# GNN attention and mixture of experts on one core: the shared expert moved into the attention loop

## Chip, cores and metric

The kernel runs on one core of one Trainium2 chip. The metric is the device time of one execution in microseconds (us). Several executions of the kernel before gave a median of 1062.84 us (1062.75 to 1064.11). One more execution was profiled; all rows of this document come from such profiled executions.

## The reference, cut to what matters

Input `x` is 128 graphs of 64 nodes with 256 features, float32; that is 8192 rows. Two blocks follow one another, each with a layer norm ahead of it and a residual behind it.

```python
Wh = h @ W;  e = leaky_relu(Wh@a1 [:, None] + Wh@a2 [None, :]);  e = where(adj == 0, -1e9, e)
x  = x + elu(softmax(e) @ Wh)                       # graph attention, h = layernorm(x)
logits = xf @ gate_w.T                              # xf = layernorm(x), 8 experts
topk_w, idx = top_k(logits, 2); topk_w = softmax(topk_w)
routed = sum over the two experts of topk_w * (silu(xf @ w1[e].T) @ w2[e].T)   # hidden width 512
shared = silu(xf @ sg_gate.T) * (xf @ sg_up.T) @ sg_down.T                     # the shared expert
x  = x + routed + shared
```

## The kernel before, in words

The program has three stages, each a block of five instruction streams (TensorE, ScalarE, VectorE, GpSimd, SyncE for DMA) that order themselves by semaphores. All streams have to end one block before the next begins. Inside a stream the order is fixed as written: an instruction that waits holds everything behind it on its engine.

**Attention (`part_a`)** works on 16 groups of 512 rows (four tiles of 128 rows). It is software pipelined: the body `i` of the loop works on group `i+3` (first layer norm, transposed columns `xnT`), `i+2` (product with `W`, `wh_tile`, four tiles), `i+1` (scores, mask, softmax), `i` (attention times `Wh`, elu, residual `x2`, statistics of the second norm), `i-1` (second norm `xn2`, its transpose `xn2T`, the logits of the router) and `i-2` (choice of two experts, place of each row in its expert's region, and eight indirect DMAs on GpSimd that scatter the rows into DRAM, `scatter`). GpSimd also computes the reciprocal roots for both norms (`layer_norm`, four small instructions each). The groups' `x2` and the transposed columns `xn2T` are stored to DRAM (lines 289 and 292). Most PSUM tensors have two buffers: `ps_W`, `ps_Z` and `ps_T` take two banks each.

**The shared expert (`part_c`)** comes next and works again on 16 groups of 512 rows. It reads `xn2T` and `x2` back. Every float32 operand of its products is split in a high part (a cast to a rounded format) and a low part (operand minus high part), and three products replace one: high-high, low-high, high-low. The columns are split by ScalarE (line 1161) and VectorE (line 1195). For each of four blocks `b` of the hidden width `up_product` issues six matmuls of 512 columns for the gate and six for the up product (line 1240); ScalarE takes Silu of the gate (line 1175), VectorE multiplies (1218), ScalarE casts (1180), VectorE makes the low part (1220). `down` then issues 48 matmuls of 256 columns in two halves (line 1258), and VectorE adds `x2` (1210). During its first 40 us GpSimd splits the eight experts' second weights (lines 1148 and 1150), and SyncE loads the first weights.

**The routed experts (`part_b`)** run over 71 tiles of 256 gathered rows, each for one expert, with split operands as well; GpSimd adds each tile's result to the output with indirect DMAs (line 914).

The code below is what the change touches.

Of the kernel before, what the change touches and what calls it, by code (L numbers as in the profile page):

```python
# [16 lines left out]
ALU = mybir.AluOpType  # L17
# [8 lines left out]
P = 128  # L26
EPS = 1e-5
SLOPE = 0.2
MASK = -1e30
# [38 lines left out]
def gat_moe(nc, x, adj, W, a, gate_wT, experts, shared, out):  # L68
# [18 lines left out]
    x2_dram = nc.dram_tensor("x2_rows", [T, D], F32, kind="Internal").ap()  # L87
    xT_dram = nc.dram_tensor("xn2_cols", [P, NG, KD, TG], F32, kind="Internal").ap()

    with ExitStack() as top:  # L90
# [7 lines left out]
        w_lo = keep("w_lo", [P, E * WC], F32R)  # L98
# [3 lines left out]
        w2_loaded = [sem(f"w2_loaded_{n}") for n in range(E)]  # L102
# [5 lines left out]
        xT = keep("xT", [P, 2, KD, TG])  # L108
        s_loaded = sem("s_loaded")
        xT_loaded = (sem("xT_loaded_even"), sem("xT_loaded_odd"))  # L110
# [7 lines left out]
def part_a(nc, top, sem, v):  # L118
# [6 lines left out]
    w_lo, w2_loaded, experts, s_raw, s_loaded, shared = (v[k] for k in ("w_lo", "w2_loaded", "experts", "s_raw", "s_loaded", "shared"))  # L125
    out = v["out"]
    regions, x2_dram, xT_dram, xT, xT_loaded = (v[k] for k in ("regions", "x2_dram", "xT_dram", "xT", "xT_loaded"))
# [3 lines left out]
    with ExitStack() as ctx:  # L131
# [3 lines left out]
        def psum(name, shape):  # L135
# [24 lines left out]
        wa_tmp = sb("wa_tmp", [P, D])  # L160
# [18 lines left out]
        xnT = sb("xnT", [P, 2, KD, TG])  # L179
# [3 lines left out]
        leaky = sb("leaky", [P, GT, N])  # L183
        mask = sb("mask", [P, GT, N])
        masked = sb("masked", [P, GT, N])
        centred = sb("centred", [P, GT, N])
# [8 lines left out]
        x2 = sb("x2", [P, 2, GT, D])  # L195
# [7 lines left out]
        xn2T = sb("xn2T", [P, 2, KD, TG])  # L203
# [16 lines left out]
        offset_step = sb("offset_step", [P, E])  # L220
        pad_row = sb("pad_row", [P, E], I32)
        big = [sb(f"big{i}", [P, NB * E]) for i in range(2)]
        tab = sb("tab", [P, 4, NB])

        ps_T = psum("ps_T", [P, KD, TG])
        ps_W = psum("ps_W", [P, 2, 512])
        ps_E = psum("ps_E", [P, 512])
        ps_P = psum("ps_P", [P, GT, P])
        ps_Z = psum("ps_Z", [P, 2, 2 * D])
# [9 lines left out]
                 "c_stats1 c_softmax c_probs c_elu c_rank c_pos c_mid c_ln1 c_ln2 c_setup c_psetup dve_held pool_held")  # L239
        S = {n: sem(n) for n in names.split()}  # L240
        for n in "a_xin a_again a_adjin x2_stored xT_stored scattered".split():
# [3 lines left out]
        x2_g = x2_dram.rearrange("(g t p) d -> p g t d", p=P, t=GT)  # L245
# [7 lines left out]
        def rounds(eng, body):  # L253

            for i in range(-3, 4):
                body(i, i % 4)
            with eng.Fori(0, (NG - 8) // 4) as n:
                for u in range(4):  # L260
                    body(n * 4 + (4 + u), u)
            for i in range(NG - 4, NG + 2):
                body(i, i % 4)

        @block.sync
        def _(sp):
# [9 lines left out]

            def body(i, slot):
# [9 lines left out]
                if inside(i - 1, NG):  # L287
                    sp.wait_ge(S["xn2T_copied"], i)
                    sp.dma_start(one(xT_dram, i - 1), xn2T[:, 1 - par]).then_inc(S["xT_stored"][1 - par], 32)
                if inside(i, NG):  # L290
                    sp.wait_ge(S["mv2_ready"], i + 1)
                    sp.dma_start(one(x2_g, i), x2[:, par]).then_inc(S["x2_stored"][par], 32)
                if inside(i + 2, NG) and inside(i, NG):

                    sp.dma_start(x_again[:, par], one(x_g, i + 2)).then_inc(S["a_again"][par], 32)

            rounds(sp, body)

            for g in range(2):
                sp.wait_ge(S["xT_stored"][g], 32)  # L300
                sp.dma_start(xT[:, g], xT_dram[:, g]).then_inc(xT_loaded[g], 32)

            sp.wait_ge(S["pad_ready"], 1)
            for e in range(E):
                first = sp.value_load(pad_row[0:1, e:e + 1], min_val=0, max_val=E * REG - BT)
                sp.dma_start(regions[bass.ds(first, BT), :].rearrange("(t p) d -> p t d", p=P), zero_rows[:]).then_inc(S["padded"], 16)
            sp.dma_start(regions[E * REG:E * REG + BT, :].rearrange("(t p) d -> p t d", p=P), zero_rows[:]).then_inc(S["padded"], 16)
            sp.dma_start(out[T:T + BT, :].rearrange("(t p) d -> p t d", p=P), zero_rows[:, :, 0:D]).then_inc(S["padded"], 16)
            for e in range(E):
                sp.dma_start(w_lo[:, e * WC:(e + 1) * WC].bitcast(F32), experts[:, e, WC:2 * WC]).then_inc(w2_loaded[e], 16)  # L310
            sp.wait_ge(S["padded"], 16 * (E + 2))
            for par in range(2):
                sp.wait_ge(S["x2_stored"][par], through(NG - 2 + par, par, 16))
                sp.wait_ge(S["xT_stored"][par], through(NG - 2 + par, par, 16))

        @block.gpsimd
        def _(pool):
# [56 lines left out]
            def body(i, slot):  # L374
# [14 lines left out]
                if inside(i - 2, NG):  # L389

                    scatter((slot + 2) % 4, par, range(BEFORE_NORM, 2 * GT))

# [5 lines left out]
        def _(act):  # L398
            def normed(g, par, dst, src, rstd, shift, ln_ready, ready, tiles=range(GT)):
                act.wait_ge(S[ln_ready], g + 1)  # L400
                for t in tiles:
                    last = act.activation(dst[:, t, 0:D], src[:, par, t], ACT.Identity,
# [4 lines left out]
            def keep_wh(g, par, t):  # L407
                act.wait_ge(S["wh_ready"], g * GT + (t + 1))
# [912 lines left out]
```

## Time and profile before

| | us |
|---|---|
| median of the runs | 1062.84 |
| the profiled execution's own time | 1064.25 |
| its span in the trace | 1062.6 |
| attention, all streams, until the shared expert's first instruction | 0 to 322.9 |
| shared expert, until the last output addition | 322.9 to 602.0 |
| routed experts, from the first load of rows | 606.15 to 1062.6 |
| TensorE busy | 914.5 |

How to read it: an engine's busy time in a stretch is what its instructions took there. Times of matmuls overlap, since they are pipelined: the distance between two starts is shorter than one instruction's duration, so a group's cost is read from starts. "PEclk" is the clock granted to TensorE as a share of its full speed: 1.00 is 2.4 GHz, 0.50 is 1.2 GHz. In the rows, POOL is GpSimd, DVE is VectorE, ACT is ScalarE, PE is TensorE's matmuls and SPq is the queue from which SyncE issues DMAs.

### The profile page before, as it was taken

To read this page: it belongs to the slowest core of one execution; us is meant where nothing else is said; L and a number is where in the kernel's file an instruction comes from. 1 tells how busy PE (TensorE), PEld (TensorE's weight loads), DVE (VectorE), ACT (ScalarE), POOL (GpSimd) and SP (SyncE) were. 2 spreads that over 40 slices of the span, in tenths; PEclk is the share of its full clock that TensorE was granted. 3 is DMA by queue.
4 is the path that set the end of the run, shared out by engine and by line. 5 is a ranking of instruction groups with operands and counts; after the bars stand their busy time and mean duration, and the time that the engine had idled before them with its cause. 6 is when DMAs were issued, how large, how long until landed. Compare 5 with 4: busy or idle time off the path is not lost. (4 is left out here: it accounts for less than half of the span.)

```text
span 1062.6 us, 21686 instructions
## 1 busy us (share of the span) xinstructions
PE 914.5 (86%) x6348; PEld 845.3 (80%) x6349; DVE 653.1 (61%) x1471; ACT 516.0 (49%) x912; POOL 456.2 (43%) x456
## 2 busy tenths in 40 slices
PE   3787787777505999999999699999999999999994
PEld 3566666666404888888888699999999999999994
DVE  3787877867447745454454366666666666666662
ACT  3665556554303333333333156656656656666561
POOL 2247777777658400000000025545545545445554
PEclk9988979877557999999999899999999999999998
DMA  6356666555496533323232235554554555545543
GB/s 207 95 189 205 195 214 204 194 191 169 146 233 223 167 131 116 99 79 99 81 97 75 71 74 85 97 86 80 96 85 82 95 84 86 93 82 92 89 61 40
DMA packets 106971, 129.81 MB, mean 122 GB/s; under 512 B 16304, under 2 KB 96432, under 8 KB 106800
## 3 DMA queue, kind: packets, MB, share of 16 engines
q1 hardware_dynamic: 80336, 93.30, 29.6%
q0 software_dynamic: 26592, 36.00, 18.6%
q8 instruction: 20, 0.33, 0.1%
q14 instruction: 23, 0.19, 0.1%
HBM read 65.41 MB, written 63.85 MB: 122 GB/s over the span
## 5 line engine op out<-in xcount | busy, mean ns | idle before, releaser
L914 POOL DMA_INDIRECT out_rows<-y_sb,rows x142 | 222.2, 1565 | 477.7 <-DVE y_sb L1006 425.3
L1054 PE MATMUL ps_Y<-w_hi,hT_hi 128*128 x568 | 164.9, 290 | 0.1
L937 ACT ACTIVATE hid<-ps_H 128x512 f32<-128x512 f32 x142 | 85.2, 600 | 164.1 <-PE ps_H L1034 163.0
L1034 PE MATMUL ps_H<-xT_hi,up_hi 128*128 128x256 f32 x568 | 159.6, 281 | 2.9 <-DVE xT_lo L991 2.9
L1054 PE MATMUL ps_Y<-w_lo,hT_hi 128*128 x568 | 160.0, 282 | 0.0
L1034 PE MATMUL ps_H<-xT_lo,up_hi 128*128 128x256 f32 x568 | 159.7, 281 | 0.0
L1034 PE MATMUL ps_H<-xT_hi,up_lo 128*128 128x256 f32 x568 | 159.4, 281 | 0.0
L1054 PE MATMUL ps_Y<-w_hi,hT_lo 128*128 x568 | 159.1, 280 | 0.0
L370 POOL DMA_INDIRECT regions<-xn,scatter_row x128 | 132.5, 1036 | 57.0 <-issue 44.8
L974 DVE TENSOR_TENSOR hT_lo<-hid,hT_hi 128x512 fp32r<-128x512 f32 x142 | 97.6, 687 | 90.4 <-ACT hT_hi L944 90.4
L1034 PEld LDWEIGHTS ps_H<-xT_hi,up_hi 128*128 128x128 f32 x568 | 107.8, 190 | 3.5 <-DVE xT_lo L991 3.5
L1054 PEld LDWEIGHTS ps_Y<-w_hi,hT_hi 128*128 128x128 f32 x568 | 107.5, 189 | 0.3 <-issue 0.3
L1034 PEld LDWEIGHTS ps_H<-xT_lo,up_hi 128*128 128x128 f32 x568 | 107.4, 189 | 0.0
L1034 PEld LDWEIGHTS ps_H<-xT_hi,up_lo 128*128 128x128 f32 x568 | 107.2, 189 | 0.0
L1054 PEld LDWEIGHTS ps_Y<-w_lo,hT_hi 128*128 128x128 f32 x568 | 106.9, 188 | 0.0
L1054 PEld LDWEIGHTS ps_Y<-w_hi,hT_lo 128*128 128x128 f32 x568 | 106.8, 188 | 0.0
L980 DVE TENSOR_TENSOR up_lo<-up_raw,up_hi 128x1024 fp32r<-128x1024 f32 x71 | 87.0, 1225 | 25.7 <-ACT up_hi L930 25.7
L1180 ACT CAST hidT_h<-hidT 128x512 fp32r<-128x512 f32 x64 | 39.7, 620 | 107.6 <-DVE hidT L1218 107.6
L944 ACT CAST hT_hi<-hid 128x512 fp32r<-128x512 f32 x142 | 89.0, 627 | 2.3
L1218 DVE TENSOR_TENSOR hidT<-ps_U,gate 128x512 f32<-128x512 f32 x64 | 44.1, 690 | 66.4 <-PE ps_U L1240 66.4
L1220 DVE TENSOR_TENSOR hidT_l<-hidT,hidT_h 128x512 fp32r<-128x512 f32 x64 | 54.9, 858 | 44.7 <-ACT hidT_h L1180 44.7
L1240 PE MATMUL ps_G<-xT_h,s_hi 128*128 128x512 f32 x128 | 50.9, 398 | 35.4 <-DVE xT_l L1195 35.4
(170 smaller groups left out, 2108.0 us busy)
## 6 DMA issues: line engine op xcount, KB each, us to landing
rows<-regions SPq DMA_DIRECT2D x71, 265.0 KB
x_sb<-in_x SPq DMA_DIRECT2D x16, 512.0 KB
x_again<-in_x SPq DMA_DIRECT2D x16, 512.0 KB
x_rows<-x SPq DMA_DIRECT2D x16, 512.0 KB
xn_cols<-xn2T SPq DMA_DIRECT2D x16, 512.0 KB
xT<-xn_cols SPq DMA_DIRECT2D x16, 512.0 KB
x_in<-x_rows SPq DMA_DIRECT2D x16, 512.0 KB
out_rows<-out_sb SPq DMA_DIRECT2D x16, 512.0 KB
```

The source lines that it names most:

```text
L370: pool.indirect_dma_start(out=regions, out_offset=bass.IndirectOffsetOnAxis(ap=scatter_row[:, par, c:c + 1], axis=0), in_=xn2[:, slot, c % ...
L914: pool.indirect_dma_start(out=out, out_offset=bass.IndirectOffsetOnAxis(ap=rows[:, slot, t, D + E:DX].bitcast(U32), axis=0), in_=y_sb[:, s ...
L937: act.activation(hid[:, ks], ps_H[:, ks], ACT.Silu).then_inc(S["silu_ready"], 1)
L944: act.copy(hT_hi[:, par, ks], hid[:, ks]).then_inc(S["hhi_ready"], 1)
L974: dve.tensor_tensor(hT_lo[:, par, ks], hid[:, ks], hT_hi[:, par, ks].bitcast(F32), ALU.subtract).then_inc(S["hlo_ready"], 1)
L980: dve.tensor_tensor(up_lo[:, par], up_raw[:, bass.ds(base, WC)], up_hi[:, par].bitcast(F32), ALU.subtract).then_inc(S["uplo_ready"], 1)
L1034: last = pe.matmul(ps_H[:, b], lhs[:, par, col], rhs[:, par, k], start=(n == 0), stop=(n == 3 * KD - 1))
L1054: last = pe.matmul(ps_Y[:, t, 0:D], lhs[:, 1 - par, k, t * P:(t + 1) * P], rhs[:, bass.ds(base + k * D, D)], start=(n == 0), stop=(n == 3 ...
L1180: act.copy(hidT_h[:, par, b], hidT[:, b % 2]).then_inc(S["hhi_ready"], 1)
L1218: dve.tensor_tensor(hidT[:, b % 2], ps_U[:, b % 2], gate[:, b % 2], ALU.mult).then_inc(S["hid_ready"], 1)
L1220: dve.tensor_tensor(hidT_l[:, par, b], hidT[:, b % 2], hidT_h[:, par, b].bitcast(F32), ALU.subtract).then_inc(S["hlo_ready"], 1)
L1240: last = pe.matmul(dst, lhs[:, m, col], rhs[:, par, k], start=(n == 0), stop=(n == 3 * KD - 1))
```

## The change

The shared expert's stage is gone as a stage of its own, and its work for group `i-2` (gate and up products, hidden) and `i-3` (down product) is put into the body `i` of the attention loop, which gets one more round at its end (bodies -3 to 18). What follows from it:

- `xn2T` and `x2` are no longer stored to DRAM and read back; `x2` keeps four groups on chip, and the output rows are stored from it.
- GpSimd makes both parts of the transposed columns, at the end of its body, behind the eight scatters and both norms: a cast of 128x1024 and a subtraction of 128x1024.
- `ps_T`, `ps_W`, `ps_Z` go from two banks to one each, and `ps_G`, `ps_U`, `ps_D` get one bank each; `xnT`, `xn2T` and the hidden parts have one buffer.
- ScalarE takes Exp and Silu in the same body.
- The order within each stream is written anew. On VectorE `out_half(R, 0)`, which frees `ps_D` for the second half of `down`, stands behind `stats_and_choice`.
- The second weights of the routed experts are loaded and split at the start of `part_b` (the first expert's are loaded early), and TensorE waits for that split in its first tiles.

The diff, cut to its core:

```diff
-        part_a(nc, top, sem, locals())
-        w_hi = keep("w_hi", [P, E * WC], F32R)
-        part_c(nc, top, sem, locals())
         part_b(nc, top, sem, locals())
...
-        ps_T = psum("ps_T", [P, KD, TG])
-        ps_W = psum("ps_W", [P, 2, 512])
+        ps_T = psum("ps_T", [P, TG])
+        ps_W = psum("ps_W", [P, 512])
-        ps_Z = psum("ps_Z", [P, 2, 2 * D])
+        ps_Z = psum("ps_Z", [P, 2 * D])
+        ps_G = psum("ps_G", [P, TG])
+        ps_U = psum("ps_U", [P, TG])
+        ps_D = psum("ps_D", [P, 2, D])
...
# GpSimd, end of body i (after both norms and the eight scatters)
+                if inside(i - 1, NG):
+                    pool.wait_ge(S["xn2T_copied"], i * 2)
+                    wait_if(pool, S["up_ready"], (i - 2) * KH)
+                    pool.tensor_copy(xT_h[:, 1 - par], xn2T[:]).then_inc(S["xhi_ready"], 1)
+                    pool.wait_ge(S["xhi_ready"], i)
+                    pool.tensor_tensor(xT_l[:, 1 - par], xn2T[:], xT_h[:, 1 - par].bitcast(F32), ALU.subtract).then_inc(S["xlo_ready"], 1)
...
# TensorE
+            def gate_and_up(F, par, b):
+                if b == 0:
+                    pe.wait_ge(S["xlo_ready"], F + 1)
+                wait_if(pe, S["silu_ready"], F * KH + b)
+                up_product(ps_G[:], 0, par, b).then_inc(S["gate_ready"], 1)
+                wait_if(pe, S["hid_ready"], F * KH + b)
+                up_product(ps_U[:], 1, par, b).then_inc(S["up_ready"], 1)
+            def down(R, h):
+                wait_if(pe, S["out_ready"], R * 2 + h)
...
+                        if h == 0 and t == 0:
+                            pe.wait_ge(S["hlo_ready"], R * KH + (k + 1))
...
# TensorE, body i in order: scores(i+1), attend(i, 0), down(i-3, 0), attend(i, 1), wh_tile(i+2, 0),
#   down(i-3, 1), prefixes(i-2), wh_tile 1, turn(xn2, 0), gate_and_up(i-2, 0), turn(xn2, 1),
#   gate_and_up 1, transposes of the probabilities, wh_tile 2, logits(i-1), gate_and_up 2,
#   wh_tile 3, turn(xn, 0), gate_and_up 3, turn(xn, 1)
# ScalarE, body i in order: elu_exp(i, 0), normed(xn2), elu_exp(i, 1), Exp of the logits, wh 0,
#   Exp of the scores, wh 1, xn2T 0, silu 0, xn2T 1, hid_high 0, silu 1, probsT, hid_high 1, wh 2,
#   normed(xn), silu 2, wh 3, hid_high 2, xnT 0, silu 3, xnT 1, hid_high 3
...
# VectorE, body i
+                if hasY:
+                    scores(Y, 1 - par)
+                if hasY:
+                    softmax_step(Y, 1)
+                if hasV:
+                    relu(V, par, 0)
+                if hasY:
+                    softmax_step(Y, 2)
+                if hasV:
+                    x2_half(V, slot, 0)
+                if hasY:
+                    softmax_step(Y, 3)
+                if hasU or hasZ:
+                    stats_and_choice(U, Z, 1 - par, hasU, hasZ)
+                if hasY:
+                    softmax_step(Y, 4)
+                if hasR:
+                    out_half(R, (slot + 1) % 4, 0)
+                if hasV:
+                    relu(V, par, 1)
+                    x2_half(V, slot, 1)
                 if hasZ:
                     place(Z, par, zslot, 0)
+                if hasR:
+                    out_half(R, (slot + 1) % 4, 1)
                 if hasZ:
                     place(Z, par, zslot, 1)
+                if hasY:
+                    softmax_out(Y)
                 if hasZ:
                     place(Z, par, zslot, 2)
+                    place(Z, par, zslot, 3)
+                    place(Z, par, zslot, 4)
+                    hidden(Z, 0)
+                if hasV:
+                    stats2_of(V, par, slot)
                 if hasZ:
+                    hid_low(Z, 0)
+                    hidden(Z, 1)
+                    hid_low(Z, 1)
+                    hidden(Z, 2)
+                    hid_low(Z, 2)
+                if hasX:
+                    diag(X, par)
                 if hasZ:
+                    hidden(Z, 3)
+                    hid_low(Z, 3)
...
# part_b: SyncE loads the second weights of experts 1 to 7 behind the rows of the first three tiles;
# GpSimd splits expert 0 first, experts 1 to 5 one by one ahead of its bodies -1 to 3, then 6 and 7
+            for e in range(1, E):
+                sp.dma_start(w_lo[:, e * WC:(e + 1) * WC].bitcast(F32), experts[:, e, WC:2 * WC]).then_inc(S["w2_loaded"][e], 16)
+                pool.tensor_copy(w_hi[:, c], src).then_inc(S["w2_hi"], 1)
+                pool.tensor_tensor(w_lo[:, c], src, w_hi[:, c].bitcast(F32), ALU.subtract).then_inc(S["w_split"], 1)
# TensorE, before the second product of each of the first twelve tiles
+                    if waiting:
+                        pe.wait_ge(S["w_split"], pe.value_load(tile_num[0:1, bass.ds(j - 1, 1)], min_val=1, max_val=E))
```

## Rows read from the trace of the kernel before

**Rows 1.** The page: busy us of each engine, share, instructions.

```profile
PE 914.5 (86%) x6348; PEld 845.3 (80%) x6349; DVE 653.1 (61%) x1471; ACT 516.0 (49%) x912; POOL 456.2 (43%) x456
```

**Rows 2.** Busy time by stage, granted clock, DMA share, GB/s.

```profile
6.00:318.00 312.00, 209.24 (x1120) 173.10 (x1120) 218.92 (x858) 152.30 (x336) 195.49 (x272) 0.81 0.60 187
...
380.00:590.00 210.00, 210.00 (x1209) 185.74 (x1208) 100.11 (x138) 71.12 (x113) 0.00 (x0) 1.00 0.30 95
...
611.00:1049.00 438.00, 434.90 (x3688) 434.25 (x3688) 283.49 (x425) 265.67 (x424) 217.20 (x139) 1.00 0.50 84
```

**Rows 3.** Line 499, two matmuls a group: ns, first and last start.

```profile
L499 PE MATMUL ps_P<-ej_diag,same_graph x32: 379/454/767, 24.6 to 251.6; 128*128 128x256 f32 x32
```

**Rows 4.** Order of time, TensorE, one attention round: start, duration.

```profile
195.34 1.09 PE L526 MATMUL ps_T<-ident,xn 128*128 128x128 f32 x8 [0.84 <-ACT xn L402]
...
197.63 1.92 PE L536 MATMUL ps_E<-gw,xn2T 128*128 128x8 f32 x16 [0.32 <-ACT xn2T L440]
...
203.53 0.67 PE L499 MATMUL ps_P<-ej_diag,same_graph 128*128 128x256 f32 x2 [1.31 <-ACT probsT L466]
...
204.03 1.89 PE L507 MATMUL ps_Z<-wh,probsT 128*128 128x256 f32 x8
```

**Rows 5.** Order of time, VectorE, the same stretch.

```profile
201.70 0.18 DVE L627 COPY stash<-ps_E 128x32 f32<-128x32 f32 x1
...
205.24 0.38 DVE L660 BATCH_NORM_AGGREGATE mv<-stats 128x2 f32<-128x6 f32 x4
...
206.05 0.68 DVE L710 SCALAR_TENSOR_TENSOR relu_x<-ps_Z,x_again 128x512 f32<-128x512 f32 x1
```

**Rows 6.** Order of time, GpSimd, the same stretch.

```profile
199.41 1.08 POOL L370 DMA_INDIRECT regions<-xn,scatter_row  x1 [0.88 <-POOL xn L382]
...
205.64 0.23 POOL L357 TENSOR_SCALAR var_eps<-mv 128x4 f32<-128x4 f32 x1
...
208.61 1.13 POOL L370 DMA_INDIRECT regions<-xn,scatter_row  x1 [0.45 <-issue]
```

**Rows 7.** Line 1195, once a group, 348 to 590 us.

```profile
L1195 DVE TENSOR_TENSOR xT_l<-xT,xT_h x14: 1211/1225/1227, 358.2 to 570.0; 128x1024 fp32r<-128x1024 f32 x14
```

**Rows 8.** Shared expert, by form: busy us, mean ns, idle before.

```profile
L1240 PE MATMUL ps_U<-xT_h,s_hi 128*128 128x512 f32 x102 | 39.7, 389 | 0.0
...
L1218 DVE TENSOR_TENSOR hidT<-ps_U,gate 128x512 f32<-128x512 f32 x51 | 35.3, 692 | 62.7 <-PE ps_U L1240 62.7
L1220 DVE TENSOR_TENSOR hidT_l<-hidT,hidT_h 128x512 fp32r<-128x512 f32 x50 | 34.6, 693 | 35.1 <-ACT hidT_h L1180 35.1
L1180 ACT CAST hidT_h<-hidT 128x512 fp32r<-128x512 f32 x50 | 31.0, 620 | 77.5 <-DVE hidT L1218 77.5
L1175 ACT ACTIVATE gate<-ps_G 128x512 f32<-128x512 f32 x51 | 30.5, 598 | 63.4 <-PE ps_G L1240 63.4
```

**Rows 9.** Order of time, ScalarE, at the shared expert's start.

```profile
326.84 1.28 ACT L1175 ACT_TABLE_LOAD   x1
```

**Rows 10.** Order of time, GpSimd, 318 to 346 us.

```profile
322.95 1.04 POOL L1148 CAST w_hi<-w_lo 128x1024 fp32r<-128x1024 f32 x1 [10.31 <-POOLq L131]
...
338.76 2.42 POOL L1150 TENSOR_TENSOR w_lo<-w_lo,w_hi 128x1024 fp32r<-128x1024 f32 x1
```

**Rows 11.** Order of time, VectorE, 318 to 346 us.

```profile
339.07 2.65 DVE L1220 TENSOR_TENSOR hidT_l<-hidT,hidT_h 128x512 fp32r<-128x512 f32 x1 [0.69 <-ACT hidT_h L1180]
```

**Rows 12.** Single microseconds around the last stage, columns of rows 2.

```profile
605.00:606.00 1.00, 0.00 (x0) 0.00 (x0) 0.00 (x0) 0.00 (x0) 0.00 (x0) 0.50 0.00 0
...
614.00:615.00 1.00, 1.00 (x7) 1.00 (x6) 0.00 (x0) 0.66 (x2) 0.00 (x0) 0.50 0.79 170
...
616.00:617.00 1.00, 0.61 (x6) 0.37 (x4) 0.29 (x1) 0.79 (x2) 0.00 (x0) 1.00 0.03 10
```

**Rows 13.** Order of time, end of the shared expert to the experts.

```profile
601.27 0.69 DVE L1210 SCALAR_TENSOR_TENSOR out_sb<-ps_D,x_in 128x512 f32<-128x512 f32 x1 [2.09 <-PE ps_D L1258]
...
606.15 3.33 SPq L882 DMA_DIRECT2D rows<-regions  x3
```

More of the change, by code:

```diff
@@ L307, in _ @@
[L307 to L310, printed above, removed]
+                if inside(i - 3, NG):
+                    sp.wait_ge(S["out_ready"], (i - 2) * 2)
+                    sp.dma_start(one(out_g, i - 3), x2[:, (slot + 1) % 4]).then_inc(S["stored"][1 - par], 32)
@@ new lines, in silu, with hid_high @@
+            def silu(F, b):
+                act.wait_ge(S["gate_ready"], F * KH + (b + 1))
+                wait_if(act, S["hid_ready"], F * KH + (b - 1))
+                act.activation(gate[:, b % 2], ps_G[:], ACT.Silu).then_inc(S["silu_ready"], 1)
+            def hid_high(F, b):
+                act.wait_ge(S["hid_ready"], F * KH + (b + 1))
+                if b == 0:
+                    wait_if(act, S["down_ready"], F * 2)
+                act.copy(hidT_h[:, b], hidT[:, b % 2]).then_inc(S["hhi_ready"], 1)
@@ L490, in wh_tile, with attend, turn @@
                 last.then_inc(S["wh_ready"], 1)
+            def attend(V, par, h):
+                wait_if(pe, S["relu_ready"], V * 2 + h)
+                for n in range(2):
+                    t = 2 * h + n
+                    last = pe.matmul(ps_Z[:, n * D:(n + 1) * D], probsT[:, t], wh[:, par, t, 0:D], start=True, stop=True)
+                last.then_inc(S["z_ready"], 1)
+            def turn(src, k, ready):
+                for t in range(GT):
+                    last = pe.transpose(ps_T[:, t * P:(t + 1) * P], src[:, t, k * P:(k + 1) * P], ident[:])
+                last.then_inc(S[ready], 1)
@@ new lines, in down @@
+            def down(R, h):
+                wait_if(pe, S["out_ready"], R * 2 + h)
+                for t in range(2):
+                    n = 0
+                    for k in range(KH):
+                        if h == 0 and t == 0:
+                            pe.wait_ge(S["hlo_ready"], R * KH + (k + 1))
+                        col = slice((2 * h + t) * P, (2 * h + t + 1) * P)
+                        for lhs, rhs in ((hidT_h, s_hi), (hidT_l, s_hi), (hidT_h, s_lo)):
+                            last = pe.matmul(ps_D[:, t], lhs[:, k, col], rhs[:, 2, k * D:(k + 1) * D],
+                                             start=(n == 0), stop=(n == 3 * KH - 1))
+                            n += 1
+                last.then_inc(S["down_ready"], 1)
@@ L502, in body @@
                     pe.wait_ge(S["probsT_copied"], V + 1)
[L503 to L510 removed]
+                    attend(V, par, 0)
+                if hasR:
+                    down(R, 0)
+                if hasV:
+                    attend(V, par, 1)
                 if isinstance(i, int) and i == -2:
@@ new lines, in stats2_of @@
+            def stats2_of(V, par, slot):
+                ce = Chain(dve, S["c_elu"], V * GT)
+                dve.wait_ge(S["x2_ready"], V * 2 + 2)
+                for t in range(GT):
+                    ce.step(dve.bn_stats(stats2[:, t], x2[:, slot, t]))
+                ce.wait()
+                wait_if(dve, S["ln2_ready"], V - 1)
+                hold(dve, S["dve_held"])
+                for t in range(GT):
+                    last = dve.bn_aggr(mv2[:, par, t], stats2[:, t])
+                last.then_inc(S["mv2_ready"], 1)
@@ L917, in body @@
                 hold(pool, S["issued"])
-            steps(pool, body)
+            split_down(0)
+            for j in range(-1, 4):
+                body(j, j % 8)
+            for e in range(6, E):
+                split_down(e)
+            with pool.Fori(0, LOOPS) as n:
+                for u in range(8):
+                    body(n * 8 + (4 + u), (4 + u) % 8)
+            for j in range(4 + 8 * LOOPS, NB + 1):
+                body(j, j % 8)
             for par in range(2):
```

624 lines of the change are left out of this document (254 added, 370 removed).

## Prediction

> **What bounds the kernel now.** I read the busy line of the page first, then the table by stage. TensorE is busy for 914.5 of 1062.6 us [rows 1], but not evenly [rows 2]: in the shared expert (380 to 590) and the routed experts (611 to 1049) it has almost no gap and the full clock, 1.00; in attention it is busy 209.2 of 312 us at a mean clock of 0.81. So the last two stages are as long as their matmuls, and attention is not. The line of the scores tells what sets attention's pace: 16 groups from 24.6 to 251.6 us, 15 distances, 15.1 us a round [rows 3]. GpSimd fills that round: five scatters take 199.41 to 205.64, a norm about 2.7 with the gap behind it, to the next scatter at 208.61 [rows 6]; eight scatters at 1.25 and two norms at 2.5 make 15.0. The shared expert needs 16.3 us a group: 14 instructions of line 1195 from 358.2 to 570.0, 13 distances [rows 7]. Serial, a group costs 15.1 + 16.3 = 31.4 us. The change puts both in one round, so the question is how long that round is.
>
> **TensorE's own work in it.** From attention, at full clock: scores 0.6, attention 1.9, product with W 1.9 (the shape of line 507 but for two columns), two transposes at 1.1, logits 1.9 [rows 4], the probabilities' transposes 0.6 (half a transpose of eight), prefixes about 0.4 (my estimate from their place between these rows): 9.6 in starts. From the shared expert 16.3, of which a block of gate and up is 2.7 (twelve matmuls of 512 columns, twice the starts of 256) and each half of down 2.7. Together 25.9 us. If nothing waited, a round would save 5.5.
>
> **What waits.** I lay out a full round from the start of the scores at 0; durations on VectorE are from starts.
> TensorE: scores, attend 0, down half 0, attend 1, W tile 0: 0.6 + 0.95 + 2.7 + 0.95 + 0.5 = 5.7. Then down half 1 waits for `ps_D`, now one bank, to be read by `out_half(R, 0)`.
> VectorE: the previous round ends late. The last up product ends 0.5 ahead of the scores (one turn is behind it); hidden 0.7, ScalarE's copy and cast 1.2 [rows 8], low part 0.7, so VectorE is free at 2.0. Mask, score, leaky 1.0; relu needs Exp, and ScalarE is free at 1.3, loads a table (1.28 [rows 9]) and takes 0.6: 3.2. Relu 0.6, masked and half of x2 1.1, row maximum 0.3, `stats_and_choice` 3.9 (stash at 201.70 to the last aggregate at 205.6 [rows 5]), centred 0.4, out half 0.7 (the shape of relu [rows 5]): 10.2. TensorE stands from 5.7 to 10.2, 4.5 us, and the round is 25.9 + 4.5 = 30.4. I looked for a second stall behind it: prefixes to the last turn follow without one, each hidden block being read within 1 us.
> GpSimd: after down half 1 (12.9) come prefixes 0.45, place 0 0.35, out half 0.65, place 1 0.5, softmax out 1.5, places 2 to 4 1.0; rows are placed at 17.4. Five scatters 6.2, a norm 2.7, three scatters 4.0: the cast starts at 30.3, the end of the round. It takes 1.04 [rows 10], then the subtraction 2.4, up to 3.5 of the next round. VectorE wants its own last subtraction at 1.3. In the shared expert's first 40 us, where GpSimd ran the same two instructions of this size, that subtraction took 2.65 instead of 0.69 [rows 8, 11]: it was held until GpSimd's ended. Here it would start at 3.5, end at 4.2, and the chain to the out half ends at 12.2 (the 0.2 lost at Exp is absorbed): TensorE stands 6.5, the round is 32.4. Bounds of the hold: 0, if the phase is off by 3 us, and 3.4, if cast and subtraction both fall in the chain. I take 2.0 because the phase follows itself: the placing of rows comes behind down half 1, and so moves with the stall. The Trainium skill (SBUF — State Buffer, "Who interferes with whom") says that VectorE with two SBUF inputs and GpSimd reading SBUF exclude each other for a whole instruction; the trace agrees with its 2.65.
> Clock: at the last stage's start, 4 us after the last matmul, the clock was 0.50, and after 611 it took until 615 to 616 of matmuls to be 1.00 again [rows 12, 13]. A stall of 6.5 us in each round should end the same way, so down half 1 and what follows run some 3.8 us at 1.2 GHz and lose half, 1.9. Bounds 0 and 3.3 (attention's mean clock of 0.81 [rows 2] over 17 us). The round: 34.3 us.
> ScalarE loads a table twice a round, 2.6 us, on 9.5 + 4.9 us of work in a round of 34; only the load ahead of Exp lies in the chain, and with the hold it is covered by it. The Trainium skill (ScalarE: Activation LUTs, "What ACT_TABLE_LOAD costs") gives 1.28 for the load and 1.38 more for draining, 2.66 a switch; the row shows the 1.28, no row the rest. By it Exp would end 1.4 later: nothing with the hold, some 17 us over twelve rounds without.
>
> **The sum.** Round 0 starts at 37 (34.5 before, plus 2.5 for single banks while the pipeline fills). Round 0 is 18: a plain attention round and three weight casts and subtractions, 3 us of them bare; this work opened the old stage too. Round 1 16. Round 2, without down, 27. Rounds 3 to 12 343. Rounds 13 to 15, where first norm, W product and scores drop out, 33 + 31 + 27 = 91. Rounds 16 to 18: 20 + 17.5 + 7.5 = 45. End at 577, against 601.2 before, where the last out addition starts [rows 13]: 24 us gained. The 5 us to the first load of rows [rows 13] stay: last store, barrier.
> DRAM traffic falls by four 512 KB transfers a group; at a DMA share of 0.60 [rows 2] it bounded nothing, so I give it nothing. SyncE's stream now waits for relu ahead of `x_again` and for out ahead of the store, two rounds before either is needed. The scatters stay 15 of GpSimd's 18.5 us a round.
> Routed experts: the second weights' load (seven times 512 KB) comes behind three loads of rows and ahead of the fourth. At attention's 187 GB/s [rows 2] the 4.7 MB up to the fourth tile's rows take 25 us, and TensorE turns to them some 21 us after the start: 0 to 4. GpSimd's eight splits, 3.5 each, come ahead of its first adds; the adds are late by up to two tiles, which `y_sb`'s four slots just cover. VectorE is 65% busy there and is held up to 2.4 us in each of eight tiles, on the path for part of them. Together I take 5, bounds 0 and 15. Split expert 0 adds about 1 of this.
> So 1064.25 - 24 + 5 = 1045.2 in the profiled execution's terms; the median of the runs is 1.4 lower: **1044 us**.
>
> **The rivals.**
> *Near the matmuls.* If GpSimd's instructions miss VectorE's chain and the clock holds, the round is 30.4: 3.9 less in some twelve rounds, 997. For it: in attention TensorE is idle a third of the time and still has 0.81 [rows 2]. Against: a gap of 4.5 us is as long as the 4 us that ended at 0.50 [rows 12]. If VectorE's order also cost nothing (25.9) it would be near 950, where I see no reason. Chance 0.25.
> *Slower, by round trips on single banks.* Gate b+1 waits for Silu b in `ps_G`; Silu b stands behind the cast of hidden b-1 on ScalarE, which waits for a product that on VectorE stands behind `place` and the second norm's statistics. In the old stage with two banks hidden had 62.7 us of slack in 51 blocks [rows 8], so it costs nothing there; with one bank each lateness reaches TensorE at once. At 0.9 us in each of four blocks the round is 38: 1044 + 3.7 x 12 = 1088. It decides from a round of 34.3 + 19/12 = 35.9 on, that is 0.4 a block. Against: my layout finds hidden 0 at 17.4 against an up product ending at 17.0. Chance 0.26.
> *The last stage pays more*: late rows and late adds take 15, not 5: 1054. Chance 0.05.
> *GpSimd doesn't do its part in time.* The columns' low part ends at 3.5 in the next round and is wanted at about 15, so this gives no change of the forecast; it would decide only beyond a delay of 11 us. Chance 0.02, with a time near 1100.
>
> **How the numbers follow.** The forecast has 0.42: its own range 1018 to 1068, two microseconds a round either way. Holding eight of ten cases over these means 992 to 1086. Slower by over 0.2% (2 us, about what a measurement of this kernel can tell): the single banks, the late columns and the upper end of the forecast's own: 0.30. Faster 0.67, within 0.2% 0.03.
>
> **What would show it.** The score line repeats every 34 us in the loop; TensorE's largest idle is ahead of `ps_D`, about 6.5 us, ended by VectorE's out half; the granted clock is 0.50 behind it. VectorE's last low part, or mask and leaky, takes over 2 us next to GpSimd's subtraction. There are two table loads a round. The first load of rows is near 582. I am wrong if the score line is at 30 or below, if the idle is spread over the four gate blocks, or if the last stage is over 15 us longer.

## The result, and the profile after

The changed kernel takes 1070.72 us (median of five runs, 1070.17 to 1072.92) against 1064.11 us for the kernel before on the same chip: a ratio of 1.0061, interval 1.0039 to 1.0083. It is 0.6% slower, where 1.9% faster was forecast. The profiled execution has a span of 1070.3 us at a mean granted clock of 0.944.

The page of the changed kernel, busy time by engine (as [rows 1]):

```profile
PE 915.3 (86%) x6348; PEld 842.1 (79%) x6349; DVE 657.1 (61%) x1455; ACT 543.4 (51%) x926; POOL 514.9 (48%) x488
```

Busy time by stretch (columns of [rows 2]): one round of the loop, rounds 14 to 18, the joint between the loop and the experts, the experts.

```profile
308.60:342.60 34.00, 29.04 (x168) 25.14 (x167) 20.77 (x62) 16.95 (x31) 16.16 (x20) 0.95 0.25 82
474.00:592.60 118.60, 95.69 (x558) 84.34 (x556) 65.55 (x157) 43.55 (x69) 51.95 (x53) 0.93 0.15 52
593.00:611.60 18.60, 0.00 (x0) 0.00 (x0) 8.32 (x33) 0.00 (x0) 0.88 (x1) 0.59 0.65 202
611.60:1056.00 444.40, 435.10 (x3692) 433.33 (x3692) 299.72 (x426) 267.39 (x426) 251.46 (x155) 0.99 0.53 93
```

The score line as in [rows 3] (ns, first and last start):

```profile
L603 PE MATMUL ps_P<-ej_diag,same_graph x32: 377/380/635, 27.5 to 474.0; 128*128 128x256 f32 x32
```

One round in order of time on TensorE (start, duration, in brackets the idle time before and what ended it); half 0 of `down` starts at 309.72, half 1 at 319.66:

```profile
308.61 0.60 PE L603 MATMUL ps_P<-ej_diag,same_graph 128*128 128x256 f32 x2
...
312.06 0.38 PE L591 MATMUL ps_D<-s_hi,hidT_h 128*128 128x256 f32 x1 [0.92 <-DVE hidT_l L839]
...
319.66 0.44 PE L591 MATMUL ps_D<-s_hi,hidT_h 128*128 128x256 f32 x1 [3.81 <-DVE x L827]
319.89 0.41 PE L591 MATMUL ps_D<-s_hi,hidT_l 128*128 128x256 f32 x1
...
324.13 0.19 PE L533 MATMUL ps_E<-chosen,before 128*128 128x32 bf16 x1
...
329.33 0.50 PE L566 MATMUL ps_G<-xT_h,s_hi 128*128 128x512 f32 x1 [0.22 <-ACT gate L451]
...
342.62 0.60 PE L603 MATMUL ps_P<-ej_diag,same_graph 128*128 128x256 f32 x2
```

The same round on VectorE, GpSimd and ScalarE:

```profile
309.95 2.06 DVE L839 TENSOR_TENSOR hidT_l<-hidT,hidT_h 128x512 fp32r<-128x512 f32 x1 [0.82 <-ACT hidT_h L458]
...
311.93 0.28 DVE L844 TENSOR_SCALAR mask<-adj_sb 128x256 f32<-128x256 int32 x1
...
312.92 0.68 DVE L811 SCALAR_TENSOR_TENSOR relu_x<-ps_Z,x_again 128x512 f32<-128x512 f32 x1
...
318.92 0.68 DVE L827 SCALAR_TENSOR_TENSOR x<-ps_D,x 128x512 f32<-128x512 f32 x1
...
307.95 1.05 POOL L402 CAST xT_h<-xn2T 128x1024 fp32r<-128x1024 f32 x1
309.08 2.37 POOL L404 TENSOR_TENSOR xT_l<-xn2T,xT_h 128x1024 fp32r<-128x1024 f32 x1
...
309.93 1.28 ACT L424 ACT_TABLE_LOAD   x1
311.23 0.60 ACT L424 ACTIVATE exp_z<-ps_Z 128x512 f32<-128x512 f32 x1
```

The round is 34.0 us, from 308.61 to 342.62, and its largest gap is where it was forecast: TensorE stands 3.81 us ahead of `ps_D`, until VectorE's output half. Behind the gap the products of half 1 start 0.21 us apart instead of 0.12 for about 3.5 us, so its 24 products take 4.47 us. The clock in single microseconds (columns of [rows 12]) fell to 0.50, and was 1.00 again in the microsecond that begins 4.3 us after the restart:

```profile
320.00:321.00 1.00, 1.00 (x7) 1.00 (x7) 0.89 (x2) 0.00 (x0) 0.91 (x2) 0.50 0.56 129
324.00:325.00 1.00, 1.00 (x14) 0.90 (x13) 0.41 (x3) 0.00 (x0) 0.00 (x0) 1.00 0.00 0
```

So the loop came out near what was said of it, and round 14 starts at 474.0, where the terms of the sum also add up to 474. That exact agreement is luck: round 0 starts at 42.1 instead of 37 (why is open), and rounds 3 to 12 (340.1 instead of 343) and 13 (30 instead of 33) give it back. The time was lost behind it, in two places. The first is rounds 16 and 17, which the sum had counted at 20 and 17.5 us. By TensorE's first starts in rounds 16, 17 and 18 (532.67, 560.01 and 584.23) they took 27.3 and 24.2. Both of TensorE's waits for VectorE, for the low part and for the output half, stay in them. The rows are those of TensorE, and then those of VectorE ahead of the wait of 3.13:

```profile
532.67 0.28 PE L591 MATMUL ps_D<-s_hi,hidT_h 128*128 128x256 f32 x1
...
536.45 0.39 PE L591 MATMUL ps_D<-s_hi,hidT_h 128*128 128x256 f32 x1 [2.54 <-DVE hidT_l L839]
541.64 0.53 PE L591 MATMUL ps_D<-s_hi,hidT_h 128*128 128x256 f32 x1 [3.13 <-DVE x L827]
...
560.01 0.28 PE L591 MATMUL ps_D<-s_hi,hidT_h 128*128 128x256 f32 x1
...
563.37 0.39 PE L591 MATMUL ps_D<-s_hi,hidT_h 128*128 128x256 f32 x1 [2.13 <-DVE hidT_l L839]
568.57 0.39 PE L591 MATMUL ps_D<-s_hi,hidT_h 128*128 128x256 f32 x1 [3.15 <-DVE x L827]
...
584.23 0.28 PE L591 MATMUL ps_D<-s_hi,hidT_h 128*128 128x256 f32 x1
...
534.31 2.09 DVE L839 TENSOR_TENSOR hidT_l<-hidT,hidT_h 128x512 fp32r<-128x512 f32 x1 [0.69 <-ACT hidT_h L458]
536.53 2.40 DVE L747 TENSOR_TENSOR ge<-stash 128x256 f32<-128x256 f32 x1
```

The four waits are 10.95 us. Half 1 takes 4.47 us in both rounds, 1.5 each more than the 2.97 that it takes at full clock (experiment 5), so the clock adds 3.0. Without both, the two rounds are 20.2 and 17.4 us, close to the forecast's 20 and 17.5.

The second place is the joint, which answers to [rows 13]: the last output addition starts at 592.60, the first load of rows at 611.60. That is 19.0 us, and was 4.9.

```profile
592.60 0.69 DVE L827 SCALAR_TENSOR_TENSOR x<-ps_D,x 128x512 f32<-128x512 f32 x1 [3.22 <-PE ps_D L591]
593.21 0.16 DVE L946 TENSOR_TENSOR count<-free_row,exp_base 128x8 f32<-128x8 f32 x1
...
594.52 8.35 SPq L312 DMA_DIRECT2D regions<-zero_rows  x8
...
602.12 0.20 DVE L988 TENSOR_SCALAR add_after<-fresh 128x71 int32<-128x71 f32 x1
...
603.98 1.32 SPq L301 DMA_DIRECT2D out_rows<-x  x2
...
611.60 0.45 SPq L1048 DMA_DIRECT2D rows<-regions  x1
```

The reader is to see two things here. VectorE works out the tables of the routed experts' tiles (lines 946 to 988) for 9 us while the other engines compute next to nothing (GpSimd 0.88 us). And SyncE stores the padding rows, which need the first of these tables, and only behind them the last two output stores. In the trace SyncE's chain ends later (605.3) than VectorE's tables (602.3). In the kernel before, the tables and the padding rows ran at the end of attention (VectorE's last table step and the first matmul of the shared expert, this time in the kernel before):

```profile
306.87 0.20 DVE L830 TENSOR_SCALAR add_after<-fresh 128x71 int32<-128x71 f32 x1
...
328.58 0.80 PE L1240 MATMUL ps_G<-xT_h,s_hi 128*128 128x512 f32 x1 [33.01 <-DVE xT_l L1195]
```

The tables ended there at 307.1 and the padding rows were issued by 309.2, while GpSimd issued scatters until 312.6, and TensorE waited 33 us for the new stage's first columns. In the changed kernel they stand alone at the end.

### The profile page after: what moved, and what is told of

It is laid out like the page before. It is cut to its first block and busy times, and to the rows that moved or that the text cites. A ratio compares the mean times of both kernels' runs of the same rounds, so it can differ in the third digit from the quotient of the medians.

```text
span 1070.3 us, 21567 instructions
## 1 busy us (share of the span) xinstructions
PE 915.3 (86%) x6348; PEld 842.1 (79%) x6349; DVE 657.1 (61%) x1455; ACT 543.4 (51%) x926; POOL 514.9 (48%) x488
## 5 line engine op out<-in xcount | busy, mean ns | idle before, releaser
L1096 POOL DMA_INDIRECT out_rows<-y_sb,rows x142 | 226.8, 1597 | 190.6 <-DVE y_sb L1197 137.5
L1165 DVE TENSOR_TENSOR hT_lo<-hid,hT_hi 128x512 fp32r<-128x512 f32 x142 | 109.0, 767 | 84.1 <-ACT hT_hi L1135 83.9
L591 PE MATMUL ps_D<-s_hi,hidT_h 128*128 128x256 f32 x256 | 89.1, 348 | 71.7 <-DVE x L827 55.8
L591 PEld LDWEIGHTS ps_D<-s_hi,hidT_h 128*128 128x128 f32 x256 | 59.5, 232 | 81.2 <-DVE x L827 61.6
L1171 DVE TENSOR_TENSOR up_lo<-up_raw,up_hi 128x1024 fp32r<-128x1024 f32 x71 | 92.0, 1296 | 29.9 <-ACT up_hi L1121 29.9
L1121 ACT CAST up_hi<-up_raw 128x1024 fp32r x71 | 75.2, 1059 | 26.2 <-issue 26.0
```

The source lines that it names most:

```text
L591: last = pe.matmul(ps_D[:, t], lhs[:, k, col], rhs[:, 2, k * D:(k + 1) * D], start=(n == 0), stop=(n == 3 * KH - 1))
L1096: pool.indirect_dma_start(out=out, out_offset=bass.IndirectOffsetOnAxis(ap=rows[:, slot, t, D + E:DX].bitcast(U32), axis=0), in_=y_sb[:, s ...
L1121: act.copy(up_hi[:, par], up_raw[:, bass.ds(base, WC)]).then_inc(S["uphi_ready"], 1)
L1165: dve.tensor_tensor(hT_lo[:, par, ks], hid[:, ks], hT_hi[:, par, ks].bitcast(F32), ALU.subtract).then_inc(S["hlo_ready"], 1)
L1171: dve.tensor_tensor(up_lo[:, par], up_raw[:, bass.ds(base, WC)], up_hi[:, par].bitcast(F32), ALU.subtract).then_inc(S["uplo_ready"], 1)
```

## The experiments

Each is an edit of the changed kernel (1070.72 us; ratio to the kernel before 1.0061). "Mean round" is the distance of nine score starts, 137.20 to 443.80 in the changed kernel: 34.07.

**1. The output half ahead of the statistics.**

```diff
+                if hasR:
+                    out_half(R, (slot + 1) % 4, 0)
                 if hasU or hasZ:
                     stats_and_choice(U, Z, 1 - par, hasU, hasZ)
                 if hasY:
                     softmax_step(Y, 4)
-                if hasR:
-                    out_half(R, (slot + 1) % 4, 0)
```

> The changed kernel with one line moved: VectorE takes the first half of ps_D (out_half(R, 0)) ahead of stats_and_choice instead of behind it. Theory (the wait for ps_D and the clock that falls behind it set the round): TensorE's wait of 3.8 us before the second half of down goes, and with it the 1.9 us that this half loses at 1.2 GHz; the round falls from 34.0 to about 28.5, and rounds 14 to 17 lose 4 to 5 us each: 70 us in all, 1000 us. Rival (the single banks of the gate and up blocks and ScalarE's order set the round, the ps_D wait only absorbs it): the wait shows again elsewhere and the time stays within 10 us of 1071.

Measured: 1006.53 us, ratio 0.9469 (0.9443 to 0.9495). The wait ahead of half 1 is gone, and what is left is a wait for relu, behind a mask that takes 2.50 us beside GpSimd's subtraction instead of 0.28 (order of time, VectorE, GpSimd, TensorE, this kernel):

```profile
313.35 2.50 DVE L844 TENSOR_SCALAR mask<-adj_sb 128x256 f32<-128x256 int32 x1
...
312.81 2.89 POOL L404 TENSOR_TENSOR xT_l<-xn2T,xT_h 128x1024 fp32r<-128x1024 f32 x1
...
317.29 1.13 PE L553 MATMUL ps_Z<-wh,probsT 128*128 128x256 f32 x4 [1.56 <-DVE relu_x L811]
```

The mean round falls to 29.9 (131.31 to 400.23), and rounds 14 to 18 from 118.6 to 101.4 us (428.6 to 530.0). The order of one instruction of VectorE was worth 64 us.

**2. The tables early.** The steps of lines 946 to 988 are issued one by one in the gaps of VectorE's last two rounds instead of behind the last one, and so the padding rows are stored there too.

```diff
+                    in_last(i, 0.6)      # issues as many table steps as fit in so many us
                     hidden(Z, 0)
...
-            do(dve.tensor_tensor(count[:], free_row[:], exp_base[:], ALU.subtract))
```

> The changed kernel with the tile tables and the padding rows' start moved from behind VectorE's last round into its last two rounds, in pieces between the hidden blocks. Theory (the 18.4 us between the last output addition and the first load of the experts' rows are the tables' 9 us and SyncE's ten padding stores, which before ran beside other work): the gap falls to about 5 us, with up to 3 us given back in the last rounds: 1071 to 1060. Rival (the gap is the stores' landing and the barrier, or the time is lost in the experts' stage): 1068 to 1071.

Measured: 1054.81 us, 0.9918 (0.9889 to 0.9947); the last output addition starts at 592.5 as before, and the rows are loaded 5.1 us behind it:

```profile
597.57 3.31 SPq L1071 DMA_DIRECT2D rows<-regions  x3
```

So the 14 us lost in the joint are the tables and the stores behind them (both were moved together, so their shares are not told apart), and this edit alone turns the change from slower to faster than the kernel before.

**3. Both.** 

> The output half that frees ps_D ahead of the statistics, and the tables of the routed experts worked out inside the last rounds. If the two are independent the times add up: 1006.5 - 13.5 = 993, gap from the last output addition to the first load of rows 5 us instead of 18. If the table steps, once the last rounds have less slack on VectorE, lengthen them by their own 9 us, it stays at 1002.

Measured: 993.13 us, 0.9329 (0.9303 to 0.9354); the rows' first load is at 535.42, 5.0 behind the last addition at 530.4. The two savings nearly add up: 80.1 us apart, 77.6 together.

**4. The last rounds alone.** `out_half` moved as in 1, but in rounds 15 to 18 only.

```diff
+                if hasR and isinstance(i, int) and i >= NG - 1:
+                    out_half(R, (slot + 1) % 4, 0)
                 if hasU or hasZ:
                     stats_and_choice(U, Z, 1 - par, hasU, hasZ)
```

> The output half stands ahead of the statistics in the last four rounds only (15 to 18, written out one by one); the loop is that of the changed kernel. My theory: the forecast's terms for rounds 16 and 17 were TensorE's own work, and the wait for ps_D stays in them (3.1 us each, and half clock behind it; 4.4 in round 15). Without it rounds 15 to 17 lose about 4.5 each, so the last output addition comes at about 579 instead of 592.6, as the forecast's 577 had it, and the time is 1070.7 - 13 = 1058. Rival: the last rounds are long for another reason (VectorE's ge and low parts held beside GpSimd's subtraction, the chain from GpSimd's columns), so that the order gives at most 5: 1066.

Measured: 1058.03 us, 0.9949 (0.9935 to 0.9962). The additions' line ends at 579.5 and scores at 471.3, so rounds 14 to 18 take 108.2 us instead of 118.6:

```profile
L827 DVE SCALAR_TENSOR_TENSOR x<-ps_D,x x32: 679/684/692, 111.5 to 579.5; 128x512 f32<-128x512 f32 x32
```

The 10.4 us are the wait for `ps_D` and what follows from it, but not all of them answer the 15.6 us that these rounds took over their forecast of 103. By TensorE's starts 4.1 lie in round 15 (23.5 instead of 27.6), where the forecast of 27 us was nearly met with the wait in it, and 6.4 in rounds 16 and 17 (22.2 and 23.0 instead of 27.3 and 24.2). (Another 2.7 us of this profile lie ahead of round 14, where nothing was edited.)

**5. TensorE kept busy in the gap.**

```diff
                 if hasR:
+                    if hasV:
+                        wait_if(pe, S["silu_ready"], F * KH)
+                        for n in range(14):
+                            pe.matmul(ps_G[:], s_lo[:, 0, 0:P], s_hi[:, 0, 0:512], start=True, stop=True)
                     down(R, 1)
```

> The changed kernel with 14 extra matmuls of 512 columns (3.2 us at full clock, their result overwritten) put on TensorE where it waits for ps_D. Work is added, none removed. Theory (the wait lets the clock fall, and the half of down behind it pays 1.9 us): the granted clock stays at 1.00 through the second half of down, that half takes 2.9 instead of 4.8 us, and the round falls to about 32.2: 1071 to about 1046. Rival (the clock falls for another reason or falls anyway): the round stays at 34.0 or grows by up to 1: 1071 to 1085.

Measured: 1051.03 us, 0.9882 (0.9854 to 0.991). Added work made the kernel 20 us faster: the clock of a round (302.50 to 335.05) is 1.00, and the round 32.5 us.

```profile
302.50:335.05 32.55, 30.78 (x181) 26.31 (x181) 20.80 (x62) 16.99 (x32) 16.17 (x19) 1.00 0.26 86
```

Half 1 takes 2.97 us (310.12 to the end at 313.10). The clock thus costs 1.5 to 1.6 us a round, close to the forecast's 1.9.

**6. The hold taken away, in two ways.** In one VectorE makes the low part of the columns, ahead of `place` 0, and GpSimd only casts; in the other GpSimd does both, but ahead of its second norm and its last three scatters.

```diff
-                    pool.tensor_tensor(xT_l[:, 1 - par], xn2T[:], xT_h[:, 1 - par].bitcast(F32), ALU.subtract)...
...
                 if hasZ:
+                    dve.wait_ge(S["xhi_ready"], Z + 1)
+                    dve.tensor_tensor(xT_l[:, par], xn2T[:], xT_h[:, par].bitcast(F32), ALU.subtract)...
                     place(Z, par, zslot, 0)
```

and the other form:

```diff
+                if inside(i - 1, NG):    # the same five statements, moved up
+                    pool.wait_ge(S["xn2T_copied"], i * 2)
...
                 if inside(i, NG):
                     layer_norm(i, par, mv2,
```

> The changed kernel with the low part of the transposed columns made by VectorE (1.2 us, put where it waits for the prefixes) and only the cast left on GpSimd. Theory (GpSimd's subtraction holds VectorE's last low part 2.1 instead of 0.7 us and TensorE 0.9): the round falls by 1.5 to 2.5 us, from 34.0 to about 32, and rounds 16 and 17 lose 2 each: 1071 to about 1045. Rival (the hold is hidden, or VectorE's extra 1.2 us costs as much as it frees): within 6 us of 1071.

> GpSimd's cast and subtraction of the transposed columns stand ahead of the second norm and the last three scatters instead of behind them, some 7 us earlier in its body; nothing else is changed. My theory: the subtraction (2.4 us) no longer meets VectorE's last low part of the hidden at the start of a round, so that part takes 0.7 instead of 2.1, but its gain in a loop round is small, since GpSimd meets another VectorE instruction later and the columns' transposes come no earlier: round 33.4 to 33.9 (34.0 with the hold), last rounds 14 to 18 at 108 to 112 instead of 118.6, as in the run with the low part on VectorE. Time 1070.7 - 4 - 8 = 1058. The rival that the prediction made (the hold is 2.0 of every round): round 32.0, time 1070.7 - 2.0 x 16 = 1039. If the subtraction only moves its collision to the mask and leaky instructions or to another part of the chain, nothing is gained: 1070.

Measured: 1056.78 us (0.9938, 0.9915 to 0.996) and 1058.24 us (0.994, 0.9922 to 0.9958). The two agree with one another. In the loop they gain nothing, against what both texts expected of it: the mean round is 33.96 and 34.08, and was 34.07. The order of time of the first shows why; TensorE and ScalarE:

```profile
317.59 0.58 PE L589 MATMUL ps_D<-s_hi,hidT_h 128*128 128x256 f32 x1 [4.00 <-DVE x L825]
...
322.72 0.19 PE L531 MATMUL ps_E<-chosen,before 128*128 128x32 bf16 x1
...
308.20 0.62 ACT L456 CAST hidT_h<-hidT 128x512 fp32r<-128x512 f32 x1
308.84 1.28 ACT L422 ACT_TABLE_LOAD   x1
310.13 0.60 ACT L422 ACTIVATE exp_z<-ps_Z 128x512 f32<-128x512 f32 x1
```

The waits fall from 0.92 + 3.81 to 4.00, 0.7 less; half 1 now takes 5.13 us instead of 4.47, 0.7 more, since nearly all of it runs at 1.2 GHz. Most of the gain of either comes from rounds 14 to 18, 107.6 us (473.1 to 580.7) and 108.2 (472.8 to 581.0) instead of 118.6. In rounds 16 and 17 `ge` takes 0.42 us instead of 2.40, and the wait ahead of half 1 falls from 3.13 and 3.15 to 1.17 in both rounds of the first form and 1.16 and 0.78 of the second, after which half 1 takes 2.97. VectorE's low parts are not free there in either form: one still takes up to 2.16 us beside GpSimd's cast in the first, up to 2.60 beside its subtraction in the second. `ge` of round 16 in the first:

```profile
531.53 0.42 DVE L745 TENSOR_TENSOR ge<-stash 128x256 f32<-128x256 f32 x1
```

**7. The hold at a full clock.** Edits 5 and 6 (GpSimd's split early) together.

> GpSimd's cast and subtraction ahead of the second norm, and TensorE kept busy by 14 matmuls of 512 columns, whose results are overwritten, while it waits for ps_D. It prices the hold with the clock at 1.00 on both sides (against the run with the filled wait alone: round 32.55, 1051.0 us). My theory: without the hold the output half comes 0.8 to 1.0 us earlier in a round, which the clock took back in the run that moved the split alone (33.7 against 34.0), so the round is 31.6 and the time 1051 - 0.9 x 12 - 8 in the last rounds = 1032. The prediction's price of the hold, 2.0 a round: round 30.5, 1051 - 24 - 8 = 1019. If 14 matmuls are now longer than the wait, the round is bounded by them: at least 27.5 + 3.3 = 30.8.

Measured: 1034.21 us, 0.9721 (0.9697 to 0.9745). The mean round is 31.8 (133.66 to 419.72) against 32.45 with the filled gap alone (136.23 to 428.26): the hold is worth 0.7 us a round when the clock takes nothing back, not 2.0.

**8. The hold where the gap is gone.** Edits 1 and 2 with either form of 6.

> As the run with output half first and tables early, and GpSimd's cast and subtraction ahead of the second norm and the last three scatters too. If the hold of VectorE by GpSimd's subtraction still costs the round of 29.6 something (the mask was held to 2.50 us and TensorE waited 1.6 for the first half of relu), the round is 28.3 and the time 993 - 1.3 x 14 = 975. If the round is by now set by GpSimd's own chain (scatters, norm, split and back through the rows' norm), moving it changes nothing: 993.

> As the run with output half first and tables early, and the low part of the columns made by VectorE, GpSimd keeping the cast. The hold is gone altogether, for 1.2 us more on VectorE in each round, which stands where VectorE had waited. If the hold costs the round of 29.6 its 1.6 us: round 28.0, time 993 - 1.6 x 14 = 971. If VectorE's 1.2 us is on the path: 985 to 993.

Measured: 972.84 us (0.9137, 0.9117 to 0.9157) with GpSimd's split early, 993.67 us (0.9328, 0.9304 to 0.9351) with the low part on VectorE. The first leaves TensorE no gap above 0.24 us in the round shown; one round of it by busy time (columns of [rows 2]), and GpSimd there:

```profile
301.00:329.00 28.00, 27.53 (x169) 23.70 (x168) 19.64 (x61) 16.91 (x31) 15.96 (x20) 1.00 0.33 100
...
323.82 1.05 POOL L397 CAST xT_h<-xn2T 128x1024 fp32r<-128x1024 f32 x1
324.96 2.39 POOL L399 TENSOR_TENSOR xT_l<-xn2T,xT_h 128x1024 fp32r<-128x1024 f32 x1
```

The round from 301.83 to 329.63 takes 27.8 us. With the low part on VectorE the hold is gone too, but the first gate product of the round waits for it, since it stands behind the output half and the statistics:

```profile
324.37 0.49 PE L564 MATMUL ps_G<-xT_h,s_hi 128*128 128x512 f32 x1 [1.56 <-DVE xT_l L971]
```

So 1.56 us in TensorE's way are exchanged for 1.56, and the 971 of the expectation missed for that reason: it was VectorE's time on the path. Of the places tried, GpSimd's earlier one is the better by 21 us; another place on VectorE was not run.

**9. No table switch.** The form of 6 with the low part on VectorE, and Exp in place of the gate's Silu, which is left out.

```diff
-                act.activation(gate[:, b % 2], ps_G[:], ACT.Silu)
+                act.activation(gate[:, b % 2], ps_G[:], ACT.Exp)
```

> The low part on VectorE as in the run of that name (1056.8 us, round 33.7), and ScalarE takes Exp where the reference has Silu, so that its table never changes in the loop: what is left out is the Silu, and the output differs. Where the switch costs its load alone (1.28 us, and the trace of the kernel with the low part on VectorE has Exp 0.01 us behind it), relu has waited 0.3 for Exp, so the chain to the output half gains 0.3 and the round is 33.4 or, with the clock, unchanged: 1050 to 1057. If a switch costs 1.4 more for draining (the rule that the prediction quoted), Exp comes 2.7 earlier, of which the chain can use what relu waits for, and ScalarE's work in a round falls by 5.3 instead of 2.6. The distance from the end of ScalarE's last instruction before Exp to the start of Exp tells them apart: 1.3 with the load, 0.0 without; by the rule 2.7.

Measured: 1043.91 us, 0.9812 (0.975 to 0.9875), with a wide spread (1038.19 to 1051.92), 12.9 less than with the switch, where 0 to 7 less was expected. The mean round is 32.8 (134.76 to 429.92) against 33.96. In the round shown the gap ahead of half 1 is shorter, and TensorE no longer waits 0.24 for the first Silu:

```profile
309.26 0.58 PE L589 MATMUL ps_D<-s_hi,hidT_h 128*128 128x256 f32 x1 [3.62 <-DVE x L825]
```

That is 0.6 of the 1.2 us a round. Half 1 takes 5.29 us in this round and 4.47 in the next (342.43 to 346.90), against 5.13 with the switch, and other rounds of the loop change between 5.29 and about 4.4 in the same way, so the clock gives back a further part in some rounds; how the rest divides stays open. Exp starts 0.20 us behind the end of the cast ahead of it, 0.19 of that in a wait for TensorE, where with the switch it was 1.31.

## Why the prediction was wrong

**The direction failed at the sentence "The 5 us to the first load of rows stay".** It took the distance over from the kernel before, without asking what had filled the time up to it. The code answers it: the tables of the tiles are written behind VectorE's last round, and the padding rows and the last outputs' stores wait behind them. They used to run while GpSimd's last scatters and the wait for the shared expert's first columns went on, and that cover was the very thing the change removed. Cost 14.1 us (19.0 against 4.9); experiments 2 and 3 show it, with 15.9 and 13.4 us. The prediction named no rival for this place.

**The second failed term is "Rounds 16 to 18: 20 + 17.5 + 7.5".** The first two are TensorE's own work and leave out the wait for `ps_D`, although the statistics and choice that VectorE runs ahead of the output half are still in rounds 16 and 17. Rounds 14 to 18 took 118.6 us instead of 103, and 14 of the 15.6 lie in rounds 16 and 17 (27.3 and 24.2): 10.95 of waits for VectorE (2.54 and 2.13 for the low part, 3.13 and 3.15 for the output half) and 3.0 of clock behind them. Experiment 4 takes 6.4 us out of these two rounds by the order of VectorE alone; experiment 6 takes 10 to 11 out of rounds 14 to 18 by moving GpSimd's subtraction or giving it to VectorE. The two overlap and are not to be added. These two terms make +29.7; the experts' stage, 458.7 us from the first load of rows against 456.5, is 2.8 under its +5. Together 27 us: 1044 becomes 1071.

**The loop: right in the sum, by luck, not in its terms.** The forecast was 34.3 from 25.9 of work, 6.5 of wait and 1.9 of clock. The round shown has waits of 0.92, 3.81 and 0.22, together 4.95; half 1 takes 4.47 where the first version of experiment 8 takes 2.97 (307.75 to 310.72), so the clock costs 1.5; the rest, 27.6, is work, and the round of 27.8 in that version has 27.3 of busy time. TensorE's work was taken 1.7 too low, and the wait 1.6 too high. The two cancel.

Why the work was too low can be read from the starts. The product with W was put at 1.9 us, as one row of eight records; the trace has 256 records for 16 groups, that is 16 a round, and the four tiles of the round shown take 3.75 us:

```profile
L544 PE MATMUL ps_W<-w_ext,xnT x256: 378/381/801, 16.2 to 470.8; 128*128 128x258 f32 x128
```

The other terms of attention were 1.6 too high together, so attention's part is nearly right (9.8 instead of 9.6). The shared expert's products take 17.7 us instead of 16.3: a block 2.87 instead of 2.7, the halves of down 3.3 and 3.0 instead of 2.7. Of this 0.4 stood in the old trace already, where the groups of line 1195 are 16.68 us apart except for the first distance of 11.6, which pulled the mean down to 16.3.

Why the wait was too high follows from the same layout. TensorE came to it 7.2 us into the round instead of 5.7 (the wait of 0.92, the W tile, the slower half 0), and the output half ended at 11.0 instead of 12.2.

**The hold** was sized 2.0 and measured 1.4 at the instruction (2.06 instead of 0.69), 0.7 in the round with a steady clock, and nothing in the loop's round with the gap, where the clock took it back. The Trainium skill (SBUF — State Buffer, "Who interferes with whom") says that a two-input VectorE instruction and a GpSimd instruction reading SBUF exclude each other for a whole instruction, and that copies, casts and `tensor_scalar` can be caught in the same way in their two-port modes. The traces agree for the first with 2.06 for the low part, and fit the second with 2.50 for the mask, a `tensor_scalar` with one SBUF input that takes 0.28 in the changed kernel (at 311.93).

**The table.** Two loads a round, as forecast, and none of them visible with the hold: relu starts at 312.92, Exp was done at 311.83. Without the hold relu waits 0.29 for Exp. The Trainium skill (ScalarE: Activation LUTs, "What ACT_TABLE_LOAD costs") adds 1.38 us of draining to each switch. The trace disagrees (experiment 6, first form): the cast ends at 308.82, the load starts at 308.84, and Exp starts at 310.13, 0.01 behind its end. A switch costs its 1.28 here.

**The rivals.** Round trips on single banks: it got 0.26 and was wrong. From 42 to 474 us all of TensorE's waits for Silu are 2.2 us in 8 times, at most 0.5, and experiment 8 has a round of 27.8 us on the same banks:

```profile
PE ps_G L566 <- ACT gate L451: 2.2, 8, 0.5
```

Near the matmuls: the round was 34.0, not 30.4. Late columns: no wait for them on TensorE in the changed kernel. The time lies in the range of 992 to 1086, and 3 us above the forecast's own range of 1018 to 1068. The 0.30 for slower was for other causes than the two that came.

## What to carry to other kernels

Before work is merged into a loop, list what the old idle stretch covered, and ask where each of its instructions and stores stands in every stream afterwards; a distance copied from the old trace is an assumption about its cover. Work out the rounds at the end by the same layout with waits as the full ones, since TensorE's own work there is only a lower bound. In a loop with a gap of some 4 us ahead of it on TensorE, look first at the order on the engine that ends the gap (64 us for one moved instruction), and only then at what slows that engine.

## What the runs showed of the hardware

- In the rounds shown, a gap of 3.81 us on TensorE was followed by half the clock for 3.5 us, a gap of 4.00 us by half the clock for nearly all of the next 5.1 us. Shortening the total wait by 0.7 us by joining two waits in one gave nothing back.
- Fourteen useless matmuls in the gap kept the clock at 1.00 and made the kernel 20 us faster.
- An instruction with a single SBUF input (mask, int32 to float32) took 2.50 us beside GpSimd's subtraction and 0.28 away from it (experiments 1 and 8); so it isn't only VectorE's two-input instructions that need a place away from GpSimd's large ones.
